# A cross-attention and expert kernel: routing tensors in PSUM, aggregated moments, other slots for the stack loads

## The edit

Of the tensors of the routing, four of twelve `rt` planes (3, 5, 7, 10) and all `r4` columns but the first move from SBUF to the second bank of `work_ps` in PSUM; the first column becomes `top`. The statistics of each residual block are taken one step after the residual itself, and `bn_aggr` turns them into mean and variance one step later, block by block, in place of six small operations on all blocks; norm and routing move by one step. The loads of stacked heads are issued in slots 2 and 3 of each group of four instead of in every second slot.

```diff
--- before.py
+++ after.py
@@ -395,13 +395,14 @@
         zero_rows = x_res[:, 0:2, :]
         bv_wide = x_res[:, 2, :].rearrange("p (k c) -> p k c", c=P)
         stats = sb("stats2", [P, TT, 6])
-        small = sb("small", [P, 8, TT])
+        mean_var = sb("mean_var", [P, TT, 2])
+        small = sb("small", [P, 2, TT])
         neg_half = sb("neg_half2", [P, TT])
         xr = sb("xr", [P, TT, RW])
         x2t = wo_raw
         logits_t = sb("logits_t", [P, S])
         rt = sb("rt", [P, 12, TT, E])
-        r4 = sb("r4", [P, 10, TT])
+        top = sb("top", [P, TT])
         mask = sb("mask", [P, TT, E], BF16)
         tok_id = sb("tok_id", [P, TT])
         carry = sb("carry", [P, E])
@@ -415,6 +416,8 @@
         pv_ps = ps("pv_ps", [P, S])
         work_two = ps("work_ps", [P, 2, S])
         work_ps = work_two[:, 0, :]
+        rt_ps = work_two[:, 1, 0:12 * TT * E].rearrange("p (i t e) -> p i t e", i=12, t=TT)
+        r4_ps = work_two[:, 1, 12 * TT * E:12 * TT * E + 10 * TT].rearrange("p (i t) -> p i t", i=10)
         turn_ps = ps("turn_ps", [P, S])
 
         const_loaded = sem("const_loaded")
@@ -442,7 +445,8 @@
         x1_ready = sem("x1_ready")
         x1_stored = sem("x1_stored")
         stats2_ready = sem("stats2_ready")
-        ln_step = sem("ln_step")
+        stats_begun = sem("stats_begun")
+        mean_var_ready = sem("mean_var_ready")
         var_eps2_ready = sem("var_eps2_ready")
         rstd2_ready = sem("rstd2_ready")
         xn2_ready = sem("xn2_ready")
@@ -506,16 +510,16 @@
 
 
         PROJECT_AT = [divmod(30 + 4 * t + g, KB) for t in range(TT) for g in range(NG)]
-        RESIDUAL_AT = [divmod(34 + 4 * t, KB) for t in range(TT)]
-        MOMENTS_AT, *NORM_AT = [divmod(47 + n, KB) for n in range(3)]
-        TURN_AT = [divmod(51 + k, KB) for k in range(KT)]
-        X2T_AT = [divmod(51 + k, KB) for k in range(KT)]
-        LOGITS_AT = divmod(56, KB)
-        TAKE_LOGITS_AT, TURN_LOGITS_AT, SCORES_AT, EXP_AT = [divmod(58 + n, KB) for n in range(4)]
+        RESIDUAL_AT, STATS_AT, MOMENTS_AT = [[divmod(34 + 4 * t + n, KB) for t in range(TT)] for n in range(3)]
+        NORM_AT = [divmod(49 + n, KB) for n in range(2)]
+        TURN_AT = [divmod(52 + k, KB) for k in range(KT)]
+        X2T_AT = [divmod(52 + k, KB) for k in range(KT)]
+        LOGITS_AT = divmod(57, KB)
+        TAKE_LOGITS_AT, TURN_LOGITS_AT, SCORES_AT, EXP_AT = [divmod(59 + n, KB) for n in range(4)]
 
         MASK_STEPS, SLOT_STEPS = 9, 4
-        ROUTE_AT = [62 + i for i in range(MASK_STEPS)] + [62 + MASK_STEPS + 3 + i for i in range(SLOT_STEPS)]
-        RANK_AT = divmod(62 + MASK_STEPS + 1 - KB * H, KB)
+        ROUTE_AT = [63 + i for i in range(MASK_STEPS)] + [63 + MASK_STEPS + 3 + i for i in range(SLOT_STEPS)]
+        RANK_AT = divmod(63 + MASK_STEPS + 1 - KB * H, KB)
 
         block = ctx.enter_context(nc.Block())
 
@@ -601,12 +605,12 @@
 
                 if h % GH == 0 and group_exists(b, h // GH - 2):
                     stack_sums()
-                if not first and not tail and h in (0, 2, 4):
+                if not first and not tail and h in (2, 3):
+                    sp.wait_ge(st_done, STEPS * NG * b)
+                    load_stacks(b, H + 2 * h - 8)
+                if h >= 6 and h % GH in (2, 3) and not tail and prefetch:
                     sp.wait_ge(st_done, STEPS * (NG * b + (h - 6) // GH + 1))
-                    load_stacks(b, H + h - 6)
-                if h >= 6 and h % 2 == 0 and not tail and prefetch:
-                    sp.wait_ge(st_done, STEPS * (NG * b + (h - 6) // GH + 1))
-                    load_stacks(b + 1, h - 6)
+                    load_stacks(b + 1, h - 6 if h % GH == 2 else h - 5)
                 if not tail and h == 3:
                     at_least(sp, pv_done, KB * NG * b)
                     sp.sem_inc(v_begun, 1)
@@ -671,9 +675,9 @@
                             pool.tensor_tensor(ot_lo[:, g, :], o_t[:], f32(ot_hi[:, g, :]), ALU.subtract).then_inc(ot_lo_ready, 1)
                     if h % 2 == 1 and group_exists(b, (h - 2) // GH):
                         presum(b, (h - 2) // GH, (h - 2) % GH // 2, kb)
-                    if (h, kb) == MOMENTS_AT and not first:
+                    if (h, kb) == MOMENTS_AT[-1] and not first:
                         pool.wait_ge(var_eps2_ready, b)
-                        pool.tensor_tensor(small[:, 7, :], small[:, 6, :], neg_half[:], ALU.pow).then_inc(rstd2_ready, 1)
+                        pool.tensor_tensor(small[:, 1, :], small[:, 0, :], neg_half[:], ALU.pow).then_inc(rstd2_ready, 1)
                 if 4 <= h < 4 + TT and past_first(b):
                     send_rows(b - 2, 2 * (h - 4))
                     send_rows(b - 2, 2 * (h - 4) + 1)
@@ -783,7 +787,6 @@
             dve.wait_ge(bias_ready, 1)
             dve.tensor_tensor(bias_rows[HD:2 * HD, :], work_ps[0:HD, :], f32(bias_rows[0:HD, :]), ALU.subtract).then_inc(bias_ready, 1)
 
-            LN_STEPS = 6
             RT_STEPS = 26
 
             def slot(b, h):
@@ -806,8 +809,10 @@
                     if not first:
                         if (h, kb) in RESIDUAL_AT:
                             residual(b, RESIDUAL_AT.index((h, kb)))
-                        if (h, kb) == MOMENTS_AT:
-                            moments(b)
+                        if (h, kb) in STATS_AT:
+                            spread_of(b, STATS_AT.index((h, kb)))
+                        if (h, kb) in MOMENTS_AT:
+                            moments(b, MOMENTS_AT.index((h, kb)))
                         if (h, kb) in NORM_AT:
                             n = 2 * NORM_AT.index((h, kb))
                             norm2(b, range(n, n + 2))
@@ -828,22 +833,20 @@
                 if t == 0:
                     dve.wait_ge(x_res_loaded, 16 * b)
                 dve.scalar_tensor_tensor(x1[:, t, :], work_two[:, t % 2, :], gate[:, 0:1], x_res[:, t, :], ALU.mult, ALU.add).then_inc(x1_ready, 1)
-                dve.wait_ge(x1_ready, n)
+
+            def spread_of(b, t):
+
+                dve.wait_ge(x1_ready, TT * (b - 1) + t + 1)
                 dve.bn_stats(stats[:, t], x1[:, t, :]).then_inc(stats2_ready, 1)
 
-            def moments(b):
-                c = b - 1
-                dve.wait_ge(stats2_ready, TT * b)
-                even, odd = stats[:, :, 0:3], stats[:, :, 3:6]
-                dve.tensor_tensor(small[:, 0], even[:, :, 1], odd[:, :, 1], ALU.add).then_inc(ln_step, 1)
-                dve.tensor_tensor(small[:, 1], even[:, :, 1], odd[:, :, 1], ALU.subtract).then_inc(ln_step, 1)
-                dve.tensor_tensor(small[:, 2], even[:, :, 2], odd[:, :, 2], ALU.add).then_inc(ln_step, 1)
-                dve.wait_ge(ln_step, LN_STEPS * c + 3)
-                dve.tensor_scalar(small[:, 3], small[:, 0], 0.5, None, ALU.mult).then_inc(ln_step, 1)
-                dve.tensor_tensor(small[:, 4], small[:, 1], small[:, 1], ALU.mult).then_inc(ln_step, 1)
-                dve.tensor_scalar(small[:, 5], small[:, 2], 1.0 / D, EPS, ALU.mult, ALU.add).then_inc(ln_step, 1)
-                dve.wait_ge(ln_step, LN_STEPS * b)
-                dve.scalar_tensor_tensor(small[:, 6], small[:, 4], 0.25, small[:, 5], ALU.mult, ALU.add).then_inc(var_eps2_ready, 1)
+            def moments(b, t):
+
+                dve.wait_ge(stats2_ready, TT * (b - 1) + t + 1)
+                dve.sem_inc(stats_begun, 1)
+                dve.bn_aggr(mean_var[:, t, :], stats[:, t]).then_inc(mean_var_ready, 1)
+                if t == TT - 1:
+                    dve.wait_ge(mean_var_ready, TT * b)
+                    dve.tensor_scalar(small[:, 0, :], mean_var[:, :, 1], EPS, None, ALU.add).then_inc(var_eps2_ready, 1)
 
             def norm2(b, blocks):
                 if 0 in blocks:
@@ -851,7 +854,7 @@
 
                     at_least(dve, rows_stored, 2 * TT * 16 * (b - 1))
                 for t in blocks:
-                    dve.tensor_scalar(xr[:, t, 0:D], x1[:, t, :], small[:, 3, t:t + 1], small[:, 7, t:t + 1],
+                    dve.tensor_scalar(xr[:, t, 0:D], x1[:, t, :], mean_var[:, t, 0:1], small[:, 1, t:t + 1],
                                       ALU.subtract, ALU.mult).then_inc(xn2_ready, 1)
 
             def wide(ap):
@@ -865,56 +868,56 @@
             def route_scores(b):
                 dve.wait_ge(logits_turned, b)
                 logits = work_ps[:, 0:TT * E].rearrange("p (t e) -> p t e", e=E)
-                dve.tensor_reduce(r4[:, 0], logits, AX_X, ALU.max).then_inc(route_step, 1)
+                dve.tensor_reduce(top[:], logits, AX_X, ALU.max).then_inc(route_step, 1)
                 routed(b, 1)
-                dve.tensor_tensor(rt[:, 0], logits, wide(r4[:, 0]), ALU.subtract).then_inc(shifted_ready, 1)
+                dve.tensor_tensor(rt[:, 0], logits, wide(top[:]), ALU.subtract).then_inc(shifted_ready, 1)
 
             def route(b, i):
 
                 prob = rt[:, 2]
                 if i == 0:
                     dve.wait_ge(exp_gate_ready, b)
```

(46 more changed lines are left out.)

## The program it belongs to

```python
def _layernorm(x, axis=-1, eps=1e-05):
    m = jnp.mean(x, axis=axis, keepdims=True)
    v = jnp.var(x, axis=axis, keepdims=True)
    return (x - m) / jnp.sqrt(v + eps)

# cross-attention (16 heads), query = layernorm(x), key = value = ctx_1024
scores = jnp.einsum('bhqd,bhkd->bhqk', Q, K) / np.sqrt(D_K)
attn = jax.nn.softmax(scores, axis=-1)
ctx = jnp.einsum('bhqk,bhkd->bhqd', attn, V)
...
# expert block, x = all tokens of the layernorm
scores = jax.nn.softmax(x @ gate_w.T, axis=-1)
top_scores, sel = jax.lax.top_k(scores, K)          # K = 2 of E = 8
h = silu(ragged_dot(x_sorted, w1)) * ragged_dot(x_sorted, w3)
y = ragged_dot(h, w2)
out = zeros.at[tok_sorted].add(y * scores_sorted[:, None])
...
x = x + tanh(g_xattn[0]) * xattn(layernorm(x), ctx_1024, ctx_1024)
x = x + tanh(g_ffn[0]) * ffn(layernorm(x))
```

## Baseline

| | |
|---|---|
| time, median of three runs | 4672.82 us (4665.89 to 4675.64) |
| profiled execution, its own time | 4669.69 us |
| span of the profiled execution | 4668.0 us |
| TensorE matmul busy | 4380.9 us, 94% of the span |
| VectorE busy | 2104.7 us, 45% |
| ScalarE busy | 1534.1 us, 33% |
| GpSimd busy | 1296.5 us, 28% |
| mean granted TensorE clock | 0.955 |

### One profiled run, no edit

How to read it: one execution, slowest core, us unless ns; L and a number is a source line. 1 busy time by engine, 2 the same in 40 slices (tenths; PEclk the granted TensorE clock), 3 DMA queues, 4 the chain that set the end, 5 groups by cost and what they waited for, 6 DMA issues and landing times.

```text
span 4668.0 us, 76861 instructions
## 1 busy us (share of the span) xinstructions
PE 4380.9 (94%) x26442; PEld 3371.1 (72%) x26443; DVE 2104.7 (45%) x3935; ACT 1534.1 (33%) x2992; POOL 1296.5 (28%) x1020
## 2 busy tenths in 40 slices
PE   8999979899888889886699999999999999999999
PEld 7788834444444444443599999999999999999998
DVE  5545456666666667664324222324232242323322
ACT  2222235444444445443223222223232232323222
POOL 0000036665556656564201100202011021201100
PEclk9999979898889889898799999999999999999999
DMA  6666654444444444441411211312112121311111
GB/s 216 190 207 217 186 140 121 140 130 130 132 125 138 125 123 143 126 128 65 152 34 36 81 32 32 90 32 81 36 32 83 34 86 31 91 27 35 33 27 32
DMA packets 254317, 454.64 MB, mean 97 GB/s; under 512 B 43079, under 2 KB 62919, under 8 KB 254280
## 3 DMA queue, kind: packets, MB, share of 16 engines
q1 hardware_dynamic: 211240, 333.06, 24.9%
q0 software_dynamic: 43040, 121.13, 10.0%
HBM read 276.23 MB, written 176.82 MB: 97 GB/s over the span
## 4 chain that ended last, share of the span: by engine, by line
PE 51%; DMA 0%; DVE 0%; issue 0%; SPq 0%; ACT 0%; POOL 0%; ACTq 0%; POOLq 0%; DVEq 0%
PE up_ps L1395 11%; PE up_ps L1397 11%; PE up_ps L1396 11%; PE down_ps L1409 6%; PE down_ps L1411 6%; PE down_ps L1410 6%; PE turn_m_ps L1379 1%; DMA rows<-pad 0%; DMA xg<-rows 0%; DMA ident_m<-in_ident_dram 0%; POOL out_dram L1235 0%; DVE up_lo L1337 0%; ACT L1277 0%; ACT up_hi L1277 0%; SPq L1198 0%
## 5 line engine op out<-in xcount | busy, mean ns | idle before, releaser
L1395 PE MATMUL up_ps<-xt_hi,up_hi 128*128 128x256 f32 x4416 | 1237.3, 280 | 5.5 <-DVE up_lo L1337 5.5
L1397 PE MATMUL up_ps<-xt_lo,up_hi 128*128 128x256 f32 x4416 | 1233.0, 279 | 0.0
L1396 PE MATMUL up_ps<-xt_hi,up_lo 128*128 128x256 f32 x4416 | 1232.9, 279 | 0.0
L798 DVE TENSOR_REDUCE m_cols<-smax_ps 128x1 f32<-128x512 f32 x1024 | 685.0, 685 | 476.5 <-PE smax_ps L963 468.1
L723 ACT ACTIVATE p_exp<-st_ps 128x512 f32<-128x512 f32 x1024 | 600.9, 597 | 761.9 <-PE st_ps L972 750.0
L1395 PEld LDWEIGHTS up_ps<-xt_hi,up_hi 128*128 128x128 f32 x4416 | 829.6, 188 | 9.1 <-issue 5.9
L1397 PEld LDWEIGHTS up_ps<-xt_lo,up_hi 128*128 128x128 f32 x4416 | 830.8, 188 | 0.0
L1396 PEld LDWEIGHTS up_ps<-xt_hi,up_lo 128*128 128x128 f32 x4416 | 826.8, 187 | 3.2
L1235 POOL DMA_INDIRECT out_dram<-y,id_u x138 | 214.4, 1554 | 2027.1 <-DVE y L1346 1988.4
L1356 DVE TENSOR_TENSOR h_raw<-gated_half,up_ps 128x256 f32<-128x256 f32 x552 | 232.6, 422 | 1119.5 <-ACT gated_half L1296 1119.3
L687 POOL TENSOR_TENSOR p_sum<-p_exp 128x512 f32<-128x512 f32 x512 | 642.5, 1277 | 322.3 <-ACT p_exp L723 320.7
(11 more groups left out here) (178 smaller groups left out, 5410.5 us busy)
## 6 DMA issues: line engine op xcount, KB each, us to landing
xg<-rows SPq DMA_DIRECT2D x70, 512.0 KB, 4.0
qst<-q_parts SPq DMA_DIRECT2D x128, 256.0 KB, 4.4
kst<-k_parts SPq DMA_DIRECT2D x128, 256.0 KB, 5.3
up_raw<-in_w_dram POOLq DMA_DIRECT2D x32, 1024.0 KB, 6.8
ctx_raw<-in_ctx_t_dram SPq DMA_DIRECT2D x16, 1024.0 KB, 6.7
x_tok<-in_x_dram SPq DMA_DIRECT2D x16, 1024.0 KB, 9.1
k_parts<-kst_hi SPq DMA_DIRECT2D x64, 256.0 KB, 6.1
k_parts<-kst_lo SPq DMA_DIRECT2D x64, 256.0 KB, 5.1
```

The lines of the kernel that those rows point to most:

```text
L798: dve.tensor_reduce(m_cols[:, n % 2, KB * j + kb:KB * j + kb + 1], smax_ps[:, kb % 2, :], AX_X, ALU.max).then_inc(max_done, 1)
L1395: pe.matmul(out, up_hi[:, w, k, cols], xt_hi[:, k, :], start=(k == 0), stop=False)
L1396: pe.matmul(out, up_lo[:, w, k, cols], xt_hi[:, k, :], start=False, stop=False)
L1397: last = pe.matmul(out, up_hi[:, w, k, cols], xt_lo[:, k, :], start=False, stop=(k == KT - 1))
```

## Measured

The edit saved 3.0% of the run time.

The changed kernel takes 4529.42 us (median of four runs, 4526.75 to 4532.83) where the kernel before takes 4672.65 us: a ratio of 0.9696, 95% interval 0.9679 to 0.9713, so 143 us less. That is faster than the forecast range (4540 to 4635 us).

A forecast was written before the change was run, and what follows sets the result against it. The prediction took TensorE to bound the attention stage, held up by waits for VectorE's row maxima and the m_rows transfer. It took 40 + 50 = 90 us off 4672.8 us, giving about 4583 us, range 4540 to 4635.

The forecast's parts named there:

- The price of a wait: Attention stage: the time expected back from two TensorE waits, 40 + 50 = 90 us, comes straight off 4672.8 us.
- the transfer of m_rows: Attention stage, about once a batch: of 45.1 us that TensorE waits for this transfer, about 40 us come back.
- VectorE's row maxima: Attention stage: of 89.7 us that TensorE waits for these in 82 waits, 50 to 55 us come back.
- The loads: Slot 4: two heads' loads go out just ahead of the m_rows transfer; moving them behind it returns about 40 us.
- The routing in PSUM: In and behind odd slots, VectorE operations with two SBUF operands wait for GpSimd; a PSUM operand avoids about 1 us each.
- The moments: Aggregates replace two slow subtractions and additions; residual and statistics take two steps; counted within the 50 to 55 us.
- The way to the other side: PSUM accesses or loads bunched in slots 2 and 3 cost 2 us a batch: about 4705 us, chance of slower 0.03.

## Review

### Why the prediction was wrong: the direction was right, the clock was missing

The main cause of the 143 us is that waits of TensorE of 2 to 3 us went away, 38 of them before and 8 after in the attention stage, and that such a wait is paid twice: by its length, and by slower matmuls behind it. In the profiled executions the span fell by 136.8 us; 68.1 us of it is time in which TensorE stood still, and 68.7 us is the same 26442 matmuls taking less busy time, because the granted clock of the attention stage rose from 0.90 to 0.96.

**The price of a wait: the step that failed.** The forecast added up the waits that would go, 40 us for the transfer of m_rows and 50 us for VectorE's row maxima, and took 90 us off the time. These two terms were about right: over the whole span the two waits gave up 47.4 and 52.4 us. What failed is the sum over them, which priced a wait at its own length and put the matmuls behind it at no change. Behind a 3.27 us wait of the kernel before, eight matmuls took 1.79 us in place of 1.06 us; behind a 2.48 us wait the granted clock was 0.50, which is the 1.2 GHz level, for six microseconds. With matmuls whose results are never read put into such waits of the kernel before, and nothing else earlier, the slow stretch behind them went, and the kernel took 14 us less (the wait for m_rows, ratio 0.9973) and 28 us less (the wait for a row maximum behind the second norm's statistics, ratio 0.994). With both filled at once it took 4658.7 against 4662.7 us, no measurable difference, although the clock was 0.965 to 0.969 in every run, against 0.953 to 0.959. So the fillings show the mechanism. The 68.7 us are what the two traces show of TensorE's busy time; that a higher clock alone, with VectorE and the transfers as late as before, would bring as much is not shown. The Trainium skill, "TensorE: Matmul & The Clock Gate", section "HAM oscillation — how this bites in real kernels", tells of a kernel in which waits for a DMA, of about 3 to 5 us, bring TensorE's clock down each time. This trace agrees, with 1.79 for 1.06 us behind the 3.27 us wait for m_rows, and shows the same behind a wait of 2.48 us for VectorE.

**New waits.** The forecast had no term for them. TensorE, earlier than before, ran into GpSimd's part of the projection input (22.8 to 41.7 us), the logits (0.8 to 10.2 us) and the exponentials (1.7 to 7.1 us): 33.7 us given back. Of 99.8 us of waits removed, 68.1 us less idle time is what remained over all. So the forecast of 90 us was 22 us too high for the idle time that it was about, and 53 us too low for the whole because the clock, with 68.7 us, was left out: two errors that in part cancelled.

**The loads.** That the loads of stacked heads, issued just ahead of the transfer of m_rows, made it late was right: with the loads alone moved, the waits for m_rows fell from 48.3 to 0.8 us and the kernel took 47 us less. TensorE's idle time fell by 22.9 us in that run, its busy time by 19.3 us.

**The routing in PSUM.** That small operations of VectorE wait for GpSimd when their operands lie in SBUF, and not with one in PSUM, was right: with this part alone a comparison and a product of the routing went from 1199 and 1194 ns to 185 and 192 ns, and the kernel took 81 us less. In the batch of the kernel before that was looked at, each of the two ended within 0.1 us of the end of an addition of GpSimd. The Trainium skill, "SBUF — State Buffer", section "SBUF: two separate sides", has the rule: GpSimd and VectorE share one pair of ports, and a GpSimd operation, or a VectorE operation in a mode that uses two ports or with two SBUF inputs (the latter only against a GpSimd operation that reads SBUF), holds the pair for the whole instruction while the other waits. The runs agree, with 1199 and 185 ns for the same comparison. The forecast named only operations with two operands. With one operand it happens too: a cast of `slot_u` from SBUF already took 1162 ns in the kernel before, and with the PSUM part alone the copy and the addition of `tok_id` became slow in turn (172 to 1157 ns and 171 to 1180 ns). GpSimd's work is still there, and what has only SBUF operands can meet it. The cast in the kernel before, 1000 to 1500 us:

```profile
L939 DVE CAST slot_u<-r 128x4 uint32<-128x4 f32 x6 | 7.0, 1162 | 0.2
```

**The moments.** These are the statistics of the second norm, which the forecast counted with the routing. Alone, in steps of their own, they took 56 us off while TensorE's idle time fell by 11.8 us only: the waits for the row maxima went from 83 to 106 in number and from 2.9 to 1.7 us at the longest, all waits of 2 us or more from 38 to 9, and the busy time fell by 50.3 us. Some four fifths of this part's gain, in the execution profiled, is matmuls at a higher clock.

**The way to the other side.** The forecast said that the time could rise to 4705 us if work in PSUM or the bunched loads held VectorE and the spread of the reciprocals up. VectorE's busy time fell by 107.4 us, from 2104.7 to 1997.3, and in none of the lists of TensorE's waits does a line of the loads appear.

What stays open: why the parts are worth 184 us one by one and 143 us together. New waits and a clock that can only be won back once would both do this; no run here separates them. Open too is why both fillings together, with a higher clock, brought no time.

### What to carry to other kernels

Where TensorE is the engine that sets the time, list its waits by length and not only by sum: one of 2 to 3 us costs its length and then a stretch at the lower clock; here 68.1 us less idle time went with 68.7 us less busy time. Look at the granted clock of the stage, and split any change of the span into busy and idle time of that engine at the same instruction count. Small operations of VectorE beside a busy GpSimd took six to seven times their time here (1199 for 185 ns, 1180 for 171 ns); an operand in PSUM took them out of its way. A move by a step does so for one operation and can put another in the way: with the moments' part alone, which moves the routing by one step, one product with `rev` went from 1194 to 192 ns and the other from 192 to 1160 ns.

### What the runs showed of the hardware that was not expected

- The clock fell behind short waits: 0.66 over the five microseconds behind the 2.18 us wait for `ot_lo` that the changed kernel still has.

```profile
1087.00:1092.00 5.00, 5.00 (x18) 2.29 (x19) 1.35 (x2) 0.60 (x1) 4.36 (x4) 0.66 0.14 56
```

- Nearly the same idle time of TensorE (275.3 for 287.1 us) in more and shorter pieces came with 50.3 us less busy time when the moments alone were changed. The Trainium skill, "TensorE: Matmul & The Clock Gate", section "What's actually happening", where it speaks of a kernel's first matmuls, puts the penalty of the clock's ramp under 1% of a typical kernel's span. Here the slow stretch comes back behind long waits, and the difference between two kernels alone is 68.7 of 4668.0 us, 1.5%, so that figure does not cover it.
- A copy of 32 elements took 1157 ns on VectorE and 172 ns in the kernel before, at the same line of the program, with nothing of its own changed: only the routing's operands had moved to PSUM.
